# A two-layer graph attention kernel: weights as one packed array, x as two transfers, and the or over the kept tiles in later slots

### What is the reference?

```python
for W, a in ((L0_W, L0_a), (L1_W.T, L1_a)):
    h = maximum(layernorm(x), 0)              # x: 8192 x 64
    Wh = h @ W                                # 64 x 64
    e = leaky_relu((Wh @ a[:64])[:, None] + (Wh @ a[64:])[None, :], 0.2)
    p = softmax(where(adj > 0, e, -9e15), axis=1)   # adj: 8192 x 8192, int32, 0 or 1
    x = x + elu(p @ Wh)
```

### Which lines change?

The two W and the two attention vectors are packed on the host into one array of 128 rows of 196 floats, which one transfer brings in. Two of the tensors that TensorE turned them into before get buffers of their own. x, eight transfers before, comes in two: the first group of rows (2 KB in each partition) and the other seven (14 KB in each partition). The or of the 16 kept tiles leaves their jobs and is done at slots 44 to 47, 60 to 63, 76 to 79 and 92 to 95, behind the masks of those slots' own jobs.

```diff
         hs1 = sb("hs1", [F2, 2])
         hsrep = sb("hsrep", [F2, P])
-        wside = sb("wside", [F, 2, F2])
-        acols = sb("acols", [F, 2, 2])
+
+
+        wp = sb("wp", [F2, F + F2 + 4])
+        turned_w = [sb("turned_w0", [F, F2]), sb("turned_w1", [F2, F])]
+        wstack = [wp[:, 0:F], turned_w[1][:]]
+        wside = [turned_w[0][:], wp[0:F, F:F + F2]]
+        acols = [wp[0:F, F + F2 + 2 * layer:F + F2 + 2 * layer + 2] for layer in range(2)]
         stats = sb("stats", [P, 5, NB])
         mhalf = sb("mhalf", [P, NB])
...
 
         adj_in = [sem(f"adj_in{n}") for n in range(KEPT + EARLY + AHEAD)]
-        w_in = [sem("w_in0"), sem("w_in1")]
-        x_in = [sem(f"x_in{m}") for m in range(NG)]
+        w_in = sem("w_in")
+        x_in = [sem("x_in_first"), sem("x_in_rest")]
         consts = sem("consts")
         ident_made = sem("ident_made")
...
         SROW_STEPS = (3, 5)
 
+        KEPT_ORS = [g * LOADS + j for g in range(2, 6) for j in range(LOADS - 4, LOADS)]
+
         @block.sync
         def _(sp):
-            for m in range(NG):
-                sp.dma_start(xs[:, rows_of(m)], x[:, rows_of(m)]).then_inc(x_in[m], 16)
+            for n, blocks in enumerate((slice(0, NB), slice(NB, JB))):
+                sp.dma_start(xs[:, blocks], x[:, blocks]).then_inc(x_in[n], 16)
             for h in range(2):
                 n = slice(h * HB, (h + 1) * HB)
...
                 nc.scalar.activation(ex[:, n], ex[:, n], ACT.Exp, scale=-1.0).then_inc(ex_ready, 1)
 
-            for layer in range(2):
-                w = ws[layer]
-                if layer == 0:
-                    act.dma_start(wstack[0:F, 0, :], w).then_inc(w_in[layer], 16)
-                    act.dma_start(wstack[F:F2, 0, :], w).then_inc(w_in[layer], 16)
-                else:
-                    act.dma_start(wside[:, 1, 0:F], w).then_inc(w_in[layer], 16)
-                    act.dma_start(wside[:, 1, F:F2], w).then_inc(w_in[layer], 16)
-                a = avs[layer]
-                a_t = a.rearrange("(t f) o -> f (t o)", t=2) if len(a.shape) == 2 else a.rearrange("(t f) -> f t", t=2)
-                with nc.allow_non_contiguous_dma("128 floats"):
-                    act.dma_start(acols[:, layer], a_t).then_inc(w_in[layer], 16)
+            act.dma_start(wp[:], w).then_inc(w_in, 16)
             for t in range(STEPS):
                 u = 2 * (t - LAG)
...
 
             def prepare(layer):
-                pe.wait_ge(w_in[layer], 48)
+                pe.wait_ge(w_in, 16)
                 bank = acc[:, layer]
                 if layer == 0:
-                    nc.tensor.transpose(bank[0:F, 0:F2], wstack[:, 0, :], ident[:]).then_inc(w_turned, 1)
+                    nc.tensor.transpose(bank[0:F, 0:F2], wstack[0], ident[:]).then_inc(w_turned, 1)
                 else:
-                    nc.tensor.transpose(bank[0:F2, 0:F], wside[:, 1, :], ident[0:F, 0:F]).then_inc(w_turned, 1)
+                    nc.tensor.transpose(bank[0:F2, 0:F], wside[1], ident[0:F, 0:F]).then_inc(w_turned, 1)
                 pe.wait_ge(w_ready, layer + 1)
-                nc.tensor.matmul(bank[0:F2, 130:132], wside[:, layer, :], acols[:, layer], start=True,
+                nc.tensor.matmul(bank[0:F2, 130:132], wside[layer], acols[layer], start=True,
                                  stop=True).then_inc(wa_done, 1)
 
...
                 if layer == 0:
                     dve.wait_ge(consts, 5)
-                    nc.vector.tensor_copy(wside[:, 0, :], bank[0:F, 0:F2]).then_inc(w_ready, 1)
+                    nc.vector.tensor_copy(turned_w[0][:], bank[0:F, 0:F2]).then_inc(w_ready, 1)
                 else:
-                    nc.vector.tensor_copy(wstack[:, 1, :], bank[0:F2, 0:F]).then_inc(w_ready, 1)
+                    nc.vector.tensor_copy(turned_w[1][:], bank[0:F2, 0:F]).then_inc(w_ready, 1)
                 dve.wait_ge(w_ready, layer + 1)
                 dve.wait_ge(wa_done, layer + 1)
                 for r in range(2):
                     rows, o = slice(r * F, (r + 1) * F), r * EW
-                    nc.vector.tensor_copy(wblk[rows, layer, o:o + F], wstack[rows, layer, :]).then_inc(wblk_ready, 1)
+                    nc.vector.tensor_copy(wblk[rows, layer, o:o + F], wstack[layer][rows]).then_inc(wblk_ready, 1)
                     nc.vector.tensor_copy(wblk[rows, layer, o + F:o + F + 1], bank[rows, 131:132]).then_inc(wblk_ready, 1)
                     nc.vector.tensor_copy(wblk[rows, layer, o + F + 1:o + F + 2],
                                           bank[rows, 130:131]).then_inc(wblk_ready, 1)
 
             def mean(m):
                 if m < NG:
-                    dve.wait_ge(x_in[m], 16)
+                    dve.wait_ge(x_in[min(m, 1)], 16)
                 else:
                     dve.wait_ge(x1_ready, m - NG + 1)
...
                 nc.vector.tensor_copy(csum[:, layer], S[0][:, 0:F]).then_inc(csum_ready, 1)
 
+            def gather(n):
+
+                if ors[0] == 0:
+                    nc.vector.tensor_copy(entries[:], u32(load_tile(n))).then_inc(or_done, 1)
+                else:
+                    dve.wait_ge(or_done, ors[0])
+                    tts(entries[:], entries[:], u32(load_tile(n)), ALU.bitwise_or).then_inc(or_done, 1)
+                ors[0] += 1
+
             def above(s):
                 dve.wait_ge(*load_sem(s))
                 dve.wait_ge(c_ready, s + 1)
                 tts(u32(a1[:, s % RING]), u32(load_tile(s)), u32(a1[:, s % RING]), ALU.bitwise_and).then_inc(a1_ready, 1)
-                if s == 0:
-                    nc.vector.tensor_copy(entries[:], u32(load_tile(0))).then_inc(or_done, 1)
-                else:
-                    dve.wait_ge(or_done, s)
-                    tts(entries[:], entries[:], u32(load_tile(s)), ALU.bitwise_or).then_inc(or_done, 1)
+                if s >= KEPT:
+                    gather(s)
 
             def others(s):
...
                 if s < JOBS:
                     job(s)
+                if s in KEPT_ORS:
+                    gather(KEPT_ORS.index(s))
                 if due(K_X1, s) == NG - 1:
                     odd_entries()
...
                                     .reshape(own, HALVES, LB, P).transpose(1, 3, 2, 0))
                for j in range(CORES)] for i in range(CORES)]
-    small = {"W_of_0": np.ascontiguousarray(L0_gnn_W), "a_of_0": np.ascontiguousarray(L0_gnn_a),
-             "W_of_1": np.ascontiguousarray(L1_gnn_W), "a_of_1": np.ascontiguousarray(L1_gnn_a)}
+
+
+    rows = np.hstack([L0_gnn_W, L1_gnn_W, L1_gnn_W, np.asarray(L0_gnn_a).reshape(2, F).T, np.asarray(L1_gnn_a).reshape(2, F).T])
+    small = {"weights": np.ascontiguousarray(np.vstack([rows, rows]))}
```

More of the change, by code:

```diff
@@ L47, with build @@
 LAG = 4
-def build(nc, x, adj, ws, avs, out):
+def build(nc, x, adj, w, out):
     F = x.shape[2]
@@ L54, in build, with fast @@
         ident = ctx.enter_context(nc.sbuf_tensor("ident", [P, P], F32))
-        wstack = ctx.enter_context(nc.sbuf_tensor("wstack", [2 * F, 2, F], F32))
         wblk = ctx.enter_context(nc.sbuf_tensor("wblk", [2 * F, 2, 2 * (F + 2)], F32))
-        fast(nc, x, adj, ws, avs, out, fast_int, ident, wstack, wblk)
+        fast(nc, x, adj, w, out, fast_int, ident, wblk)
         general(nc, x, adj, out, fast_int, ident, wblk)
-def fast(nc, x, adj, ws, avs, out, fast_int, ident, wstack, wblk):
+def fast(nc, x, adj, w, out, fast_int, ident, wblk):
     _, JB, F = x.shape
@@ L547, in sum_nodes @@
                 scratch_free()
-                nc.tensor.matmul(S[0][:, 0:F], hsrep[:], wstack[:, layer, :], start=True, stop=True).then_inc(csum_done, 1)
+                nc.tensor.matmul(S[0][:, 0:F], hsrep[:], wstack[layer], start=True, stop=True).then_inc(csum_done, 1)
                 sums[0] += 1
@@ L632, in _ @@
         def _(dve):
-            steps = [0]
+            steps, ors = [0], [0]
             ts, tts, stt = nc.vector.tensor_scalar, nc.vector.tensor_tensor, nc.vector.scalar_tensor_tensor
@@ L1243, in program @@
     out = nc.dram_tensor("out", (P, blocks // CORES, F), F32, kind="ExternalOutput").ap()
-    build(nc, d["x"], adj, [d["W_of_0"], d["W_of_1"]], [d["a_of_0"], d["a_of_1"]], out)
+    build(nc, d["x"], adj, d["weights"], out)
 def kernel(x, adj, L0_gnn_W, L0_gnn_a, L1_gnn_W, L1_gnn_a):
```

### What did one profiled run look like?

The page is one execution under the profiler, slowest core; times in us unless marked ns, Lnnn a source line. Parts: engine busy times, 40 slices in busy tenths (PEclk is TensorE's granted clock), DMA queues, the critical chain, the costliest instruction groups (busy, mean ns, idle before and its releaser), DMA issues.

```text
span 921.7 us, 22222 instructions; the slowest of 8 cores (910.3 to 921.7 us)
## 1 busy us (share of the span) xinstructions
PE 656.7 (71%) x9571; PEld 637.3 (69%) x9571; DVE 714.0 (77%) x977; ACT 678.0 (74%) x746; POOL 96.1 (10%) x154
## 2 busy tenths in 40 slices
PE   0048798896988787887778677859787777778341
PEld 0048787796977787887778677849787777768331
DVE  0259998986898789878996879777986789677646
ACT  0049899898797979797869797797779778775230
POOL 2131100010001000100001000100010000100000
PEclk9999889998899989999899899999999889979555
DMA  9999999559999999999999999999999999991000
GB/s 104 107 94 87 86 86 86 46 47 81 86 86 85 86 86 86 87 86 86 86 87 86 85 86 86 84 87 86 85 86 84 86 86 87 87 84 12 1 0 15
DMA packets 20582, 71.02 MB, mean 77 GB/s; under 512 B 2816, under 2 KB 3072, under 8 KB 20480
## 3 DMA queue, kind: packets, MB, share of 16 engines
q0 software_dynamic: 18432, 67.12, 87.4%
q1 hardware_dynamic: 1440, 2.36, 1.0%
q10 hardware_dynamic: 608, 0.07, 0.1%
HBM read 270.60 MB, written 0.26 MB: 294 GB/s over the span
## 4 chain that ended last, share of the span: by engine, by line
DMA 38%; DVE 25%; issue 14%; ACT 12%; PE 9%; POOL 1%; ACTq 0%; POOLq 0%; DVEq 0%
DMA ring<-adj 35%; ACT a L385 7%; DVE a L772 6%; DVE a L763 6%; PE acc L564 5%; DMA acols<-a_of 3%; ACT late L399 3%; PE S L578 2%; DVE entries L768 1%; DVE R L804 1%; DVE late L789 1%; PE S L540 1%; DVE late L777 1%; DVE stats L665 1%; DVE ex L682 1%
## 5 line engine op out<-in xcount | busy, mean ns | idle before, releaser
L385 ACT ACTIVATE a<-srow,bigd 128x1024 uint8<-128x1024 f32 x512 | 543.2, 1137 | 98.7 <-PE acc L564 98.7
L564 PE MATMUL acc<-G,a 128*128 128x130 f16 x8192 | 539.3, 228 | 44.2 <-DVE a L772 43.5
L564 PEld LDWEIGHTS acc<-G,a 128*128 128x128 fp8e4 x8192 | 519.0, 102 | 50.1 <-DVE a L772 34.3
L763 DVE TENSOR_TENSOR a<-ring,a 128x1024 uint32<-128x1024 uint32 x107 | 130.7, 1221 | 101.7 <-DMA ring<-adj 62.6
L578 PE MATMUL S<-late 128*128 128x130 f16 x1024 | 91.4, 244 | 109.1 <-issue 71.2
L578 PEld LDWEIGHTS S<-late 128*128 128x128 fp8e4 x1024 | 75.5, 110 | 115.5 <-issue 115.0
L768 DVE TENSOR_TENSOR entries<-entries,ring 128x1024 uint32<-128x1024 uint32 x107 | 130.3, 1218 | 0.0
L772 DVE TENSOR_TENSOR a<-ring,a 128x1024 uint32<-128x1024 uint32 x107 | 130.3, 1217 | 0.0
L282 POOL DMA_DIRECT2D ring<-adj x107 | 57.2, 535 | 594.8 <-DVE a L772 588.3
L399 ACT ACTIVATE late<-srow,bigd 128x1024 uint8<-128x1024 f32 x64 | 68.1, 1135 | 13.7 <-PE S L578 13.7
L789 DVE TENSOR_TENSOR late<-late,S 128x260 f32<-128x260 f32 x120 | 48.7, 419 | 19.7 <-PE S L578 19.4
(11 more groups left out here) (126 smaller groups left out, 383.0 us busy)
## 6 DMA issues: line engine op xcount, KB each, us to landing
ring<-adj POOLq DMA_DIRECT2D x107, 512.0 KB, 26.0
kept<-adj POOLq DMA_DIRECT2D x16, 512.0 KB, 48.6
late<-adj POOLq DMA_DIRECT2D x5, 512.0 KB, 70.1
xs<-x SPq DMA_DIRECT2D x8, 256.0 KB, 24.9
out<-ex SPq DMA_DIRECT2D x2, 128.0 KB, 2.3
wstack<-W_of ACTq DMA_DIRECT2D x2, 16.0 KB, 6.5
acols<-a_of ACTq DMA_DIRECT2D x2, 0.5 KB, 24.3
wside<-W_of ACTq DMA_DIRECT2D x2, 16.0 KB, 22.3
```

What stands on the lines that cost most here:

```text
L385: r = nc.scalar.activation(a1[:, s % RING, b], srow_of(0, g), ACT.Relu, bias=bigd[0][:, LB * l + b:LB * l + b + 1], scale=BIG)
L564: r = nc.tensor.matmul(chunk(k), tile[:, s % RING, n, b * P:(b + 1) * P].bitcast(FP8), G0[:, LB * l + n, c].rearrange("p t e -> p (t e)"), ...
L763: tts(u32(a1[:, s % RING]), u32(load_tile(s)), u32(a1[:, s % RING]), ALU.bitwise_and).then_inc(a1_ready, 1)
```

### How fast was the old version?

| | |
|---|---|
| time, median of 3 runs | 921.79 us (920.35 to 925.66) |
| profiled execution | 923.55 us, span of its slowest core (6) 921.7 us |
| spans of the 8 cores | 910.3 to 921.7 us |
| busy of core 6: DVE, ACT, PE | 714.0, 678.0, 656.7 us |
| DMA ring<-adj on the chain that ended last | 35% of the span |
| all DVE on that chain | 25% |
| adjacency loads: packets, MB, share of the engines' span | 18432, 67.12, 87.4% |
| x loads: 8 of 256 KB, median from issue to landing | 24.9 us |
| attention vectors (acols): 2 of 0.5 KB, median to landing | 24.3 us |
| W of layer 0 and of layer 1: 2 of 16 KB each, median to landing | 6.5 and 22.3 us |

### What was expected?

The prediction took the transfer engines' stream as the bound, with a 22 us hole. Compute 23 us earlier (15 from the start, 8 from the ors) closes nearly all of it: 921.8 less 20 to 22, about 901 us, range 894 to 911.

### What happened to the run time?

Change in run time: -2.6%.

The changed kernel takes 897.42 us (median of 4 runs, 896.47 to 899.5), the kernel before 922.1 us in 4 runs: a ratio of 0.9737, with a 95% interval of 0.9706 to 0.9768. In a second measurement on another chip it was 899.62 against 921.48 us, 0.9769 (0.9739 to 0.9799). The profiled execution took 897.43 us; the spans of its cores are 889.3 to 895.6 us, where before they were 910.3 to 921.7 us.

The account below looks back on a forecast made before the run.

Parts of the forecast that it names:

- The stream binds, and only its hole can be won: Transfer engines, 160 to 240 us: share falls to 0.66 and 0.24 against 1.02, so 22 us without transfers, nearly all closable.
- The start comes some 15 us earlier: Kernel start: packed weights land by about 15 to 20 us, so the first step comes some 15 us earlier than 37.99.
- Sixteen ors off the opening are worth 8 us, not 18: About 70 to 150 us: sixteen ors take 18 us of VectorE, but ScalarE becomes always busy after 7%, so 8 us.
- The moved ors are taken up by waits: Slots 44 to 95: the ors add 18 us to VectorE, 86% busy becoming about 91%, absorbed by waits for tiles.
- The large x transfer lands no later than the last eighth did: Start: the 1.75 MB x transfer, needed whole before the second step, lands no later than the last of the eight did.
- What follows the stream is untouched: The part after the stream of tiles, transfer share 0.07 from 830 us, was claimed to stay unchanged.
- The sum: Whole kernel: 921.8 us less 20 to 22 us, about 901 us.

### Why was the prediction right?

The forecast was 901 us, in a range of 894 to 911 us; measured were 897.42 and, on a second chip, 899.62 us.

The main cause of the measured outcome is that the early weights close a hole in the stream of adjacency tiles. Before, the 16 transfer engines had filled all 26 buffers by about 173 us and stood idle until tile 26, the first load that waits for a mask (called the first ring load here), was issued at 192.68 us. The small transfers of weights had held the first step back to 37.99 us, the attention vector of layer 1, 0.5 KB, last of all. One packed array of weights lands in 3.7 us. With that array alone, x still in eight transfers and the ors in their old places, the kernel takes 0.9738 of the time before, the ratio of the whole change being 0.9737; the hole (what the share of the transfer engines lacks to 1.02 between 150 and 230 us) is 0.1 us in the one and 0.0 in the other, against 20.9 us before (mean of the cores), and the mean span of the changed kernel's cores is 22.6 us shorter (916.0 to 893.4 us). The intervals of the two ratios, about 0.3% to either side, leave room for 3 us or so that the rest of the change may give or take.

What held the first step was as much the order of the program as the transfers. Layer 0's weights were ready at 21.7 us. The first product of the nodes with them came at 46.11 us, 8.1 us after VectorE took up x, and with layer 1's weights at 205.27 us; but the weights of both layers are prepared ahead of the first step. By an estimate from these times, preparing layer 1's later would have brought the first step forward by up to 16 us (37.99 less 21.7) with the old transfers. That was not tried.

- **The stream binds, and only its hole can be won: right.** The prediction took 22 us of missing transfers from two windows of core 6 as the most that could come back; the mean of the cores was 20.9. With the ors alone moved the hole went from 20.9 to 15.0 us and the time from 924.93 to 918.62 us. Once the hole was closed nothing more came: with the or of the 16 kept tiles left out altogether VectorE had 20.4 us less to do between 290 and 630 us and waited 19.6 us longer for tiles.
- **The start comes some 15 us earlier: the term that was mis-sized.** The prediction took the landing of the weights from the 6.5 and 22.3 us of two small neighbours and put it at 15 to 20 us. It was 3.7 us. Each of the two figures was the middle of a pair, and they grow with the place in the queue: the first load of W, issued at 0.74 us as the packed array is now, had landed in 3.4 us, the second in 9.6. VectorE took up x 29.1 us earlier, and the first mask came 23.1 us earlier. The consequence is larger than the size: the prediction needed 15 us and 8 us from the ors to reach the 23 us that close the hole, but with both transfers changed and the ors left in place the hole was 0.3 us (first ring load at 170.95 us, the time 0.9761 of before). The ors were not needed to close it. The mis-sized term does not show in the time, because the hole bounds what an early start can win.
- **Sixteen ors off the opening are worth 8 us, not 18: right in its limit, a little high in size.** Measured were 6.1 us on the way from the first mask to the first ring load with the old transfers (122.90 to 116.77 us) and 7.2 us with the new (123.96 to 116.78 us), in the mean of the cores 5.3 and 6.6. The prediction's own figures, 7% of the stretch from 70 to 150 us, give 5.6 us rather than 8. ScalarE took over as the pace, busy 20.00 of 20 us. In the changed kernel this is slack: 7.5 us between two moments for the first ring load that are both early enough.
- **The moved ors are taken up by waits: right**, by the 19.6 us above. VectorE did not go from 86% to 91% busy, as the prediction had it, but in the mean of the cores from 81% to 86% of the stretch from 290 to 630 us (276 and 292 of 340 us): the same five points, from a lower level.
- **The large x transfer lands no later than the last eighth did: right, but it is not free.** It landed in 15.4 us, the last of the eighths in 46.6. Yet the second step needs only the second eighth, and now waits 6.05 us for the whole. With x in eight and the weights packed, the second step started at 10.65 instead of 16.59 us and the first mask came 6.9 us earlier. It costs nothing here, because the hole is closed either way. With x in two transfers alone the kernel took 922.54 us beside 921.48 us.
- **What follows the stream is untouched: right.** From the last mask to the end it is 81.5 us before and 80.2 us after.
- **The sum** fell 3.6 us short on the first chip and 1.4 us on the second. The time is that of the slowest core, and the cores were unlike in their holes (17.6 to 25.6 us) and spans (11.4 us apart). With the hole gone they lie 6.3 us apart, so the slowest core fell by 26.1 us where the mean fell by 22.6. That is one execution of each; over all executions they lay 6.6 to 15.7 us apart before and 3.3 to 12.1 us in the kernels whose hole was closed. Of the mean, 1.7 us beyond the hole are not assigned to anything; the mean span of the kernel before varied by more than that from one execution to the next (913.6 to 918.6 us on the second chip).

### What carries over to other kernels?

Where one resource streams from start to end, look for the stretch in which it stands idle and for what releases it again: its width is about the most that an earlier start can win, whatever the sum of the single savings (here 22.6 us of mean span for a hole of 20.9 us). Then find the first wait of the kernel, since a transfer of half a kilobyte can hold everything behind it, and ask whether what waits there needs it yet. Savings of several parts that all serve to close the same hole do not add up; run each part alone before keeping it, and here the two x transfers and the moved ors could have been left out, as far as the intervals of 0.3% show.

### What did the runs show of the hardware?

Half a kilobyte took longer to arrive than a megabyte and three quarters. The queue of ScalarE (the two W, each loaded twice, and the attention vectors) had 608 packets that took 0.1% of the engines' span, but the attention vectors stood in the chain for 31.37 us, beside a queue of large adjacency packets that kept the engines at a share of about 1. The six transfers landed one behind the other: 3.4, 9.6, 17.3, 20.9, 23.7 and 31.4 us after their issue, which is at 4.1, 10.9, 19.3, 23.6, 27.1 and 35.7 us; the third and the last are the attention vectors. So about 23 of the 31 us went by before the five others had landed (27.1 less 4.37 us).

The same numbers packed in rows of 784 bytes came in 144 packets and landed in 3.7 us, but that transfer also stands first in its queue and is issued at 0.74 us, ahead of the first adjacency load at 1.25 us. What the packing and what the place gave was not taken apart.

The Trainium skill says in DMA: Bandwidth & Descriptors, section Queues, rings and completion order, that a transfer engine goes round the queues that have work and takes one packet from each. The trace agrees in so far as a queue with 0.1% of the work took 31 us to drain. An estimate from the counts: x in eight transfers of 128 rows had 1152 packets and the packed array of 128 rows 144, 16 more than rows in each transfer, and by that rule an attention vector of 128 single numbers has 144, a W of 64 rows 80, and all six 608, as counted. The last attention vector then has 9 packets for each of the 16 engines. It landed 8.6 us behind the transfer ahead of it, which is 0.96 us a packet, where an adjacency packet takes 0.70 us of its engine (87.4% of 16 engines' 921.7 us over 18432). That the wait is paid per packet is argued from it and was not tried on its own; a run in which x came in 288 packets instead of 1152 left the 31 us unchanged (31.30 us).

x in rows of 14 KB instead of 2 KB landed whole 15.4 us after its issue instead of 46.6 us, with an unchanged share of 1.0% of the engines' span. Little bandwidth was won by it (106 instead of 104 GB/s over the first 60 us): from 20 to 40 us the core moved 83 GB/s where it had moved 106; part of x's bytes had only come earlier (150 instead of 105 GB/s in the first 20 us).
